# Two graph layers on one core: attention probabilities split in SBUF and transposed by the DMA queue

## What was changed

The probabilities are split into halves while they are still in SBUF, row-major (`p_hi`, `p_lo`, two slots each). Each half of each row tile (128x1024 fp16) is then transposed by a DMA issued from SyncE, straight into `pT_hi` and `pT_lo`. TensorE's transposes of P are gone. ScalarE makes the leaky relu in one parametric pass, reading the s2 rows from PSUM, where they stay; the copy of them, VectorE's leaky-relu pass and the factor-4 columns are gone. `score` has three slots instead of four. The loop over pairs is written out. SyncE's queue now also carries the transposes, between the loads and stores.

```diff
-RING = 4
+RING = 3
+P_RING = 2
...
-            with eng.Fori(0, PAIRS) as q:
-                run(q * 2 + 1, 1, q)
-                run(q * 2 + 2, 2, q)
-            run(B - 1, B - 1, 0)
-            run(B, B, 0)
+            for b in range(1, B + 1):
+                run(b, b, 0)
...
+            def transpose(src, dst, t, slot):
+                k = t // TK
+                sp.dma_start_transpose(dst[:, k, :, (t % TK) * P:(t % TK + 1) * P], src[:, slot]).then_inc(p_landed[slot], 16)
+
+            def transpose_p(b, t):
+                slot = t % P_RING
+                if t % TK == 0:
+                    wait(sp, v_done, GROUPS * (b - 1) + CT * (t // TK + 1))
+                sp.wait_ge(p_hi_made, NT * b + t + 1)
+                transpose(p_hi, pT_hi, t, slot)
+                sp.wait_ge(p_split, NT * b + t + 1)
+                transpose(p_lo, pT_lo, t, slot)
...
             load(2, 2)
...
+            for b in range(B):
+                transpose_p(b, 0)
+                transpose_p(b, 1)
+                if b >= 1:
+                    store_half(b - 1, 0)
+                for t in range(2, 5):
+                    transpose_p(b, t)
+                if b >= 1:
+                    store_half(b - 1, 1)
+                transpose_p(b, 5)
+                transpose_p(b, 6)
+                if b < B - 3:
+                    load(b + 3, b + 3)
+                transpose_p(b, 7)
...
-            def keep_s2(b, s):
-                wait(act, leaky, NT * b)
-                act.wait_ge(s2_done, b + 1)
-                act.activation(s2_rows[:], tr_ps[:, s % 2], ACT.Copy).then_inc(s2_made, 1)
-
             def relu(b, s, t):
...
-                wait(act, p_tr, NT * b + t + 1 - RING)
-                act.activation(score[:, t % RING], s2_rows[:], ACT.Relu, bias=s1_col4[:, s % 2, t:t + 1],
-                               scale=4.0).then_inc(relu_made, 1)
+                wait(act, p_split, NT * b + t + 1 - RING)
+                act.activation(score[:, t % RING], tr_ps[:, s % 2], ACT.Prelu, bias=s1_col[:, s % 2, t:t + 1],
+                               scale=1.0, alpha=SLOPE).then_inc(leaky, 1)
...
-            def hi_pT(b, s, t):
-                k = t // TK
-                if t % TK == 0:
-                    wait(act, v_done, GROUPS * (b - 1) + CT * (k + 1))
-                act.wait_ge(p_tr, NT * b + t + 1)
-                act.activation(pT_hi[:, k, :, (t % TK) * P:(t % TK + 1) * P],
-                               tr_ps[:, (s + t + 1) % 2].rearrange("p (j i) -> p j i", j=NT),
-                               ACT.Copy).then_inc(pT_hi_made, 1)
+            def hi_p(b, t):
+                slot = t % P_RING
+                act.wait_ge(p_made, NT * b + t + 1)
+                wait(act, p_landed[slot], 32 * ((NT * b + t) // P_RING))
+                act.activation(p_hi[:, slot], score[:, t % RING], ACT.Copy).then_inc(p_hi_made, 1)
...
             def mix_v(bb, s, g):
...
-                pe.wait_ge(pT_split, NT * bb + TK * (k + 1))
+                for slot in range(P_RING):
+                    pe.wait_ge(p_landed[slot], 32 * (NT * bb + TK * (k + 1)) // P_RING)
...
-            def transpose_p(b, s, t):
...
-                for j in range(NT):
-                    mm = pe.transpose(tr_ps[:, (s + t + 1) % 2, j * P:(j + 1) * P],
-                                      score[:, t % RING, j * P:(j + 1) * P], ident[:])
-                mm.then_inc(p_tr, 1)
...
-            def leaky_relu(b, s, t):
-
-                dve.wait_ge(relu_made, NT * b + t + 1)
-                dve.scalar_tensor_tensor(score[:, t % RING], s2_rows[:], s1_col[:, s % 2, t:t + 1], score[:, t % RING],
-                                         ALU.add, ALU.add).then_inc(leaky, 1)
...
-            def lo_pT(b, s, t):
-                k = t // TK
-                cols = slice((t % TK) * P, (t % TK + 1) * P)
-                dve.wait_ge(pT_hi_made, NT * b + t + 1)
-                dve.scalar_tensor_tensor(pT_lo[:, k, :, cols], tr_ps[:, (s + t + 1) % 2].rearrange("p (j i) -> p j i", j=NT),
-                                         1.0, pT_hi[:, k, :, cols], ALU.mult, ALU.subtract).then_inc(pT_split, 1)
+            def lo_p(b, t):
+                slot = t % P_RING
+                dve.wait_ge(p_hi_made, NT * b + t + 1)
+                dve.tensor_tensor(p_lo[:, slot], score[:, t % RING], p_hi[:, slot], ALU.subtract).then_inc(p_split, 1)
```

More of the change, by code:

```diff
@@ L53 @@
 CUT = NT // ADJ_CUTS
-PAIRS = 3
 def two_layers(nc, x, adj, w0, bias, w1, a, beta, out):
@@ L83, in two_layers @@
         score = sb("score", [P, RING, N], F32)
-        s2_rows = sb("s2_rows", [P, N], F32)
+        p_hi = sb("p_hi", [P, P_RING, N], F16)
+        p_lo = sb("p_lo", [P, P_RING, N], F16)
         elu_neg = sb("elu_neg", [P, ELU_RING, C], F32)
@@ L115, in two_layers @@
         s1_col = sb("s1_col", [P, 2, NT], F32)
-        s1_col4 = sb("s1_col4", [P, 2, NT], F32)
         s2_col = sb("s2_col", [P, NT], F32)
         dots_out = sb("dots_out", [P, 2, C], F32)
-        max5 = sb("max5", [P, NT], F32)
+        row_max = sb("row_max", [P, NT], F32)
         neg_max = sb("neg_max", [P, NT], F32)
@@ L123, in two_layers @@
         inv_sum = sb("inv_sum", [P, 2, NT], F32)
-        ones = s2_rows[:, 0:P]
+        ones = elu_pos[:, 0, 0:P]
         w0_raw = score[:, 0, 0:CT * C].rearrange("p (k c) -> p k c", k=CT)
@@ L150, in two_layers @@
             sem, ("bn2", "stats2", "norm2_step", "norm2", "h2_made", "h2_hi_made", "h2_split"))
[L151 to L154, removed]
+        dots, s2_done = map(sem, ("dots", "s2_done"))
+        leaky, masked, neg_max_made, exp_made, beta_ready, p_made = map(
+            sem, ("leaky", "masked", "neg_max_made", "exp_made", "beta_ready", "p_made"))
+        p_hi_made, p_split = map(sem, ("p_hi_made", "p_split"))
+        p_landed = [sem(f"p_landed_{slot}") for slot in range(P_RING)]
         v_done, v_hi_made, v_split, p1_done = map(sem, ("v_done", "v_hi_made", "v_split", "p1_done"))
@@ L211, in has_next, with has_norm @@
         def has_next(s): return s < B - 1
-        def has_norm(s): return s < B - 1
+        def has_norm(s): return s < B - 2
         block = ctx.enter_context(nc.Block())
@@ L228, in load, with store_half @@
                 sp.dma_start(xin[:, s % 2], of(x_rows, b)).then_inc(x_loaded[s % 2], 16)
[L230 to L234, removed]
-            load(2, 2)
[L237 to L248, removed]
+            def transpose(src, dst, t, slot):
[9 more added lines that the diff above has]
+                transpose(p_lo, pT_lo, t, slot)
+            def store_half(b, k):
+                sp.wait_ge(out_made, ELU_RING + NT * b + TK * (k + 1))
+                sp.dma_start(out_rows[b][:, k * TK:(k + 1) * TK],
+                             xmid[:, b % 2, k * TK:(k + 1) * TK]).then_inc(out_stored[b % 2][k], 16)
+            load(2, 2)
+            for b in range(B):
[12 more added lines that the diff above has]
+                transpose_p(b, 7)
+            for k in range(NK):
+                store_half(B - 1, k)
             for parity in range(2):
@@ L377, in _ @@
                 act.wait_ge(adj_loaded[cut], 16)
-                if cut >= 2:
-                    act.wait_ge(deg_even, cut - 1)
-                act.activation(score[:, 2 + cut % 2], adj_rows[:, even], ACT.Copy,
+                wait(act, deg_even, cut)
+                act.activation(score[:, 2], adj_rows[:, even], ACT.Copy,
                                accum_out=deg[:, even:even + 1]).then_inc(deg_even, 1)
@@ L418, in hi_2 @@
                 act.activation(h2_hi[:, s % 2, t], h2_f32[:, t], ACT.Copy).then_inc(h2_hi_made, 1)
-            def keep_s2(b, s):
-                wait(act, leaky, NT * b)
-                act.wait_ge(s2_done, b + 1)
-                act.activation(s2_rows[:], tr_ps[:, s % 2], ACT.Copy).then_inc(s2_made, 1)
             def relu(b, s, t):
                 if t == 0:
-                    act.wait_ge(dots4, NK * b + NK)
-                    act.wait_ge(s2_made, b + 1)
-                wait(act, p_tr, NT * b + t + 1 - RING)
-                act.activation(score[:, t % RING], s2_rows[:], ACT.Relu, bias=s1_col4[:, s % 2, t:t + 1],
-                               scale=4.0).then_inc(relu_made, 1)
+                    act.wait_ge(dots, 2 * NT * (b + 1))
+                    act.wait_ge(s2_done, b + 1)
+                wait(act, p_split, NT * b + t + 1 - RING)
+                act.activation(score[:, t % RING], tr_ps[:, s % 2], ACT.Prelu, bias=s1_col[:, s % 2, t:t + 1],
+                               scale=1.0, alpha=SLOPE).then_inc(leaky, 1)
             def exp(b, s, t):
@@ L436, in exp @@
                 act.activation(score[:, t % RING], score[:, t % RING], ACT.Exp, bias=neg_max[:, t:t + 1],
-                               scale=SLOPE, accum_out=row_sum[:, s % 2, t:t + 1]).then_inc(exp_made, 1)
-            def hi_pT(b, s, t):
-                k = t // TK
-                if t % TK == 0:
```

(87 more changed lines are left out.)

## The program it belongs to

```python
h = relu(layernorm(x))
x = x + norm_adj @ (h @ W0) + bias          # layer 0, per batch
h = relu(layernorm(x))
hw = h @ W1                                  # layer 1, per batch
s1, s2 = hw @ a1, hw @ a2
e = leaky_relu(s1[:, None] + s2[None, :], 0.2) * adj
att = softmax(e, axis=1)
x = x + elu(att @ hw + beta * hw)
```

## Where the time went without the edit

| | |
|---|---|
| time, median of 3 | 622.07 us (621.65 to 622.31) |
| span of the profiled execution | 620.5 us |
| TensorE matmul busy | 522.2 us (84%) |
| VectorE busy | 534.2 us (86%) |
| ScalarE busy | 412.8 us (67%) |
| GpSimd busy | 286.0 us (46%) |
| DMA queue of SyncE | 22.02 MB, 10.5% of 16 engines' span |
| chain that ended last, by engine | VectorE 56%, issue 16%, TensorE 11%, ScalarE 8%, GpSimd 6% |

### Profiler output for the unedited kernel

One profiled execution on the slowest core, in us unless ns is written; L12 is line 12 of the kernel. 1 busy time (PEld: TensorE's weight loads), 2 busy tenths in 40 slices (PEclk: granted clock), 3 DMA queues, 4 the chain that ended last, 5 costly groups with the idle time before them and its releaser, 6 DMA issues.

```text
span 620.5 us, 9378 instructions
## 1 busy us (share of the span) xinstructions
PE 522.2 (84%) x2956; PEld 311.8 (50%) x2956; DVE 534.2 (86%) x1177; ACT 412.8 (67%) x645; POOL 286.0 (46%) x327
## 2 busy tenths in 40 slices
PE   2688839598989899959998899969998899858894
PEld 2544425255555455525555556535654555544552
DVE  3855797989999998979999998979999999979961
ACT  2654465767587686767497677747697668768752
POOL 0435172257535663565436653566345653533311
PEclk9999869799999899998999899989999999968999
DMA  9300200020102010020003000021003000000021
GB/s 317 131 1 1 69 0 2 0 69 2 34 1 72 31 36 2 34 69 1 34 0 102 0 34 1 34 69 34 0 0 102 0 34 1 34 2 34 2 68 34
DMA packets 20290, 23.06 MB, mean 37 GB/s; under 512 B 1184, under 2 KB 19232, under 8 KB 20256
## 3 DMA queue, kind: packets, MB, share of 16 engines
q1 hardware_dynamic: 18896, 22.02, 10.5%
q10 hardware_dynamic: 1360, 0.66, 0.4%
HBM read 14.29 MB, written 8.39 MB: 37 GB/s over the span
## 4 chain that ended last, share of the span: by engine, by line
DVE 56%; issue 16%; PE 11%; ACT 8%; POOL 6%; DMA 2%; DVEq 1%; POOLq 0%; ACTq 0%; SPq 0%
DVE score L829 12%; DVE score L823 10%; DVE dots_out L814 7%; DVE pT_lo L850 5%; DVE xmid L797 3%; ACT h_f L411 3%; DVE elu_neg L867 3%; DVE st L801 3%; DVE st L746 2%; POOL sc L291 2%; PE mix_ps L556 2%; PE mix_ps L558 2%; PE mix_ps L557 2%; DVE u_lo L855 2%; DMA adj_rows<-in_adj 2%
## 5 line engine op out<-in xcount | busy, mean ns | idle before, releaser
L317 POOL TENSOR_TENSOR xmid<-xmid,elu_neg 128x256 f32<-128x256 f32 x64 | 68.6, 1087 | 102.0 <-DVE elu_neg L867 102.0
L556 PE MATMUL mix_ps<-adjT_hi,h_hi 128*128 128x512 f16 x256 | 98.3, 384 | 13.9 <-POOL h_lo L301 12.6
L556 PE MATMUL mix_ps<-pT_hi,h_hi 128*128 128x512 f16 x256 | 98.8, 386 | 11.1 <-issue 7.4
L436 ACT ACTIVATE score<-score,neg_max 128x1024 f32<-128x1024 f32 x64 | 73.4, 1147 | 47.0 <-DVE neg_max L832 47.0
L557 PE MATMUL mix_ps<-pT_lo,h_hi 128*128 128x512 f16 x256 | 98.8, 386 | 0.0
L558 PE MATMUL mix_ps<-pT_hi,h_lo 128*128 128x512 f16 x256 | 98.5, 385 | 0.0
L557 PE MATMUL mix_ps<-adjT_lo,h_hi 128*128 128x512 f16 x256 | 98.5, 385 | 0.0
L558 PE MATMUL mix_ps<-adjT_hi,h_lo 128*128 128x512 f16 x256 | 98.3, 384 | 0.0
L823 DVE SCALAR_TENSOR_TENSOR score<-s_rows,s_col,score 128x1024 f32<-128x1024 f32 x64 | 89.6, 1400 | 5.3 <-ACT score L431 5.3
L829 DVE CUSTOM_DVE_ANT_0 score<-score,adj_rows 128x1024 f32<-128x1024 f32 x64 | 86.9, 1358 | 4.9 <-DVE score L823 4.6
L850 DVE SCALAR_TENSOR_TENSOR pT_lo<-tr_ps,pT_hi 128x1024 f16<-128x1024 f32 x64 | 77.6, 1213 | 11.8 <-ACT pT_hi L444 11.8
(11 more groups left out here) (87 smaller groups left out, 1015.5 us busy)
## 6 DMA issues: line engine op xcount, KB each, us to landing
xin<-in_x SPq DMA_DIRECT2D x9, 1024.0 KB, 5.5
out_x<-xmid SPq DMA_DIRECT2D x16, 512.0 KB, 2.9
adj_rows<-in_adj SPq DMA_DIRECT2D x4, 1024.0 KB, 12.7
score<-in_L_gnn_weight ACTq DMA_DIRECT2D x1, 256.0 KB, 5.1
score<-in_L_gnn_W ACTq DMA_DIRECT2D x1, 256.0 KB, 8.4
bias_rows<-in_L_gnn_bias ACTq DMA_DIRECT2D x1, 128.0 KB, 14.1
a_cols<-in_L_gnn_a ACTq DMA_DIRECT2D x1, 2.0 KB, 13.0
beta_col<-in_L_gnn_beta ACTq DMA_DIRECT2D x1, 0.5 KB, 14.5
```

The costliest lines, as they stand in the source:

```text
L317: pool.tensor_tensor(xmid[:, s % 2, t], xmid[:, s % 2, t], elu_neg[:, t % ELU_RING], ALU.add).then_inc(out_made, 1)
L436: act.activation(score[:, t % RING], score[:, t % RING], ACT.Exp, bias=neg_max[:, t:t + 1], scale=SLOPE, accum_out=row_sum[:, s % 2, t:t + ...
L556: pe.matmul(dst, left[0], right[0], start=first, stop=False)
```

## Measured

The kernel now needs 3.9% more time.

The changed kernel takes 645.74 us (643.54 to 647.02, 4 executions) against 621.86 us before (4 executions): ratio 1.0387, 95% interval 1.0364 to 1.0411. It is slower by 24 us, where a gain of 59 us was forecast; the time itself lies near the upper end of the stated range.

A forecast was written before the change was run, and what follows sets the result against it. The prediction took VectorE and TensorE, nearly full in each 72 us batch, as the bound, with floors of about 53 and 54 us after the change. It summed 622 - 64 + 5 = about 563 us, range 528 to 650 us.

The forecast's parts named there:

- VectorE loses 11.7 us a batch: Leaky-relu pass leaves VectorE: 1.46 us each, 8 times a batch, 11.7 us; the low-half subtraction stays at 1.21 us.
- TensorE loses 8.4 us a batch: TensorE's transposes of P go: 64 a batch, at 8.8 us for 67, about 8.4 us.
- the floor falls with it: Busy time left in a batch of 72 us: TensorE about 54 us, VectorE about 53 us.
- 8 of the 11.7 us a batch remain: Steady batches: 8 us a batch counted as gained rather than 11.7, so 8 x 8 = 64 us off.
- The allowance: Reason for 8 us, not 11.7: engines feed each other, some 8 us idle will not vanish, score has three slots for four.
- the queue had room for 16 transfers: One queue gains 16 transposing transfers of 256 KB a batch; at 2.9 us they take 46 us, hidden under 60.
- a transposing transfer of 256 KB costs no more than a plain one of 512 KB: Each added transfer in the queue was priced at 2.9 us, the landing time of plain 512 KB transfers.
- The named way to a slower kernel: Each transposing transfer holds the queue 5.5 us, 16 take 88 us and set the batch: near 750 us; slower given 0.27.
- 5 us lost at the end: Kernel's end: the last transposed tile waits for a DMA, adding some 5 us back.

## Afterwards

### Why the prediction was wrong

The main cause: the change took two pieces of slack away with the work it removed. The ring of score tiles shrank to three slots, each now held until VectorE has subtracted the low half (what the fp16 high half leaves of a probability), and ScalarE waited 108.2 us for a free slot, where such a wait was at most 1.2 us before. And the previous batch's first store was placed behind the transposes of tiles 0 and 1 in SyncE's list, which runs in order, and VectorE waited 27.4 us for it, where the trace before has no wait for a store. With a fourth slot alone the changed kernel took 602.6 us, with the store moved ahead alone 618.2 us, with both 575.1 us, against 645.7 us as it stands and 621.9 us before. The two are worth 43.1 and 27.5 us, and together 70.7 us, of the 83 us by which the forecast of 563 us was missed; the other 12 us stand between that forecast and the 575.1 us. That 645.7 us lies inside the stated range of 528 to 650 us is luck: no term of the sum made the kernel slower by a wait of this kind.

The account by runs:

| step | us | difference |
|---|---|---|
| before (on the chip of the next row) | 621.3 | |
| loop written out, a useless ninth layer norm and load gone with it | 616.2 | -5 |
| and one-pass leaky relu, TensorE still transposing | 570.9 | -45 |
| and all of the change, but with four slots and the store ahead | 575.1 | +4 |
| the change as made: three slots, the store behind transposes | 645.7 | +71 |

Point by point:

- Forecast that VectorE loses 11.7 us a batch: near as work, half as much in time. VectorE's busy time fell by 79 us in all, 9.9 us a batch. In time the one-pass leaky relu alone, in the kernel before with its loop written out, brought 45 us, 5.7 us a batch. The likely reason for less than its length is that TensorE then set the pace: it was 70% of the chain in that kernel.
- Forecast that TensorE loses 8.4 us a batch and that the floor falls with it: the transposes went, but TensorE's busy time fell by only 31.8 us, 4.0 us a batch, since its other products ran longer (one group of them 363 ns each after 291, with a mean granted clock of 0.889 after 0.951). With a fourth slot and the store ahead it fell by 59.2 us, 7.4 us a batch. In time it was worth nothing: with these two repairs, taking the transposes off TensorE gave 575.1 us where leaving them there, with the one-pass leaky relu alone, gave 570.9 us (ratios 0.9251 and 0.9185, intervals apart). By their chains the limit was TensorE's own work in the one, and in the other a relay between VectorE, ScalarE, TensorE and the queue, in which each waits for another's result. This pair also differs in where the s2 rows lie and in three tiles kept in fp16; that was not taken apart.
- Forecast that 8 of the 11.7 us a batch remain, because "score has three slots for four" and idle time will not vanish: this is the term that failed. It put the lost slot, and all else that would not vanish, at 3.7 us a batch. The fourth slot alone was worth 43.1 / 8 = 5.4 us and the store's place 27.5 / 8 = 3.4 us, and the relief itself brought 5.7 us and not 11.7. So the batch became about 3 us longer, where 8 us off were forecast. The allowance looked neither at who frees a slot nor at what stands ahead of that instruction: before, a slot came free when TensorE had transposed the tile; afterwards it came free at the low half, and for tile 2 that stands in VectorE's order behind a block that may itself wait. Counted in the profiled executions from the start of ScalarE's leaky relu to the end of what frees the slot, a slot was held 17.9 us in the mean before and 19.9 us after (tiles 0 to 2: 4.5, 3.5 and 5.7 us longer). How the 43.1 us divide between the missing slot and the later release no run shows. Moving the low half of tile 2, with the mask of tile 4 and the beta of tile 3, ahead of that block, with three slots, took ScalarE's wait from 108 to 66 us and 11.7 us off the time (634.0 us), but it took VectorE's wait for the store from 27.4 to 3.7 us as well.
- The store: not in the sum at all. The forecast asked whether the queue had room for 16 transfers, and it had; it did not ask what else stood in the same list, in which order, and who waits for that. In one batch, around 300 us of the trace, the store's data was ready 10.8 us before its turn came.
- Forecast that a transposing transfer of 256 KB costs no more than a plain one of 512 KB, 2.9 us, and hides: right in the main, 3.2 us measured, and TensorE waited only 10.2 us in all for transposed tiles. ScalarE waited 6.8 us for a transfer to free one of the two slots of the high half; that ring was not changed in any run. The named way to a slower kernel, a queue blocked by transfers of 5.5 us each, did not happen. The kernel became slower by another road.
- Forecast of 5 us lost at the end, where the last transposed tile waits for a DMA: the size is close, the reason only in part. From the last batch's spreading of s2 to the end it takes 75.5 us instead of 68.2 us, 7.3 us more, and with the two repairs 68.9 us, where the kernel before with the one-pass leaky relu alone takes 61.9 us. Up to that point the kernel with the two repairs, without TensorE's transposes, is 3.8 us ahead of this one (501.1 against 504.9 us); what it gains there it loses at the end. In the changed kernel's last batch the chain holds one transfer, of 3.66 us, and what waited for it was ScalarE's next high half; TensorE waited 1.0 us. What makes up the rest was not taken apart.
- The lower clock is not a cause of its own. TensorE's mean granted clock fell from 0.951 to 0.889, and the profile shows TensorE waiting for halves that ScalarE and VectorE made late. With the fourth slot and the store ahead, and nothing done for the clock, it was 0.943; whatever the clock cost beyond that is inside the 70.7 us.

### What to carry to other kernels

When a change moves a step off one engine, list for each buffer who frees it now, where that instruction stands in its engine's order, and what stands ahead of it; a ring that was one slot shorter and freed later cost 43 us here, nearly all of the 45 us that the removed pass had brought. A queue that runs in order is an engine: a short store behind a transfer that waits for data inherits that wait, though the queue is mostly idle. And work taken off an engine that feeds on the others pays only up to the next limit: look at what the chain consists of once the first gain is taken, before paying for the second. A run that moves one instruction to test one wait can remove another wait too: read all the waits of that run before calling it a test.

### What the runs showed of the hardware

Transposing transfers moved at about half the rate of plain ones. The page after gives SyncE's queue 54.54 MB and 38.8% of 16 engines' span; the kernel with the one-pass relu alone, which has the same plain traffic, gives it 20.97 MB and 10.9%:

```profile
q1 hardware_dynamic: 153024, 54.54, 38.8%
```
```profile
q1 hardware_dynamic: 17856, 20.97, 10.9%
```

If the plain traffic takes as long in both, the difference is 33.57 MB in 0.388 x 645.1 - 0.109 x 566.8 = 188.5 us of all 16 engines, 178 GB/s or 1.47 us for each of the 128 transfers; the plain traffic alone runs at 20.97 MB in 61.8 us, 339 GB/s. The transposes are 135,168 packets, 1,056 a transfer, of 248 bytes in the mean. The Trainium skill ("Advanced Engine Details and Errata", section X-Bar Transpose (TRN2)) calls transposing DMAs as fast as regular ones, at 350 to 400 GB/s; here the measurement disagrees by a factor of two, though a landing time of 3.2 us hid it. Each also held SyncE's queue for 1.23 us to issue, at the median, where a store took 0.4 to 0.6 us.

ScalarE's parametric pass cost no more than the plain relu: with the one-pass leaky relu alone 1.15 us for 128x1024 from SBUF, after 1.14 us for the relu before, and 1.11 us from PSUM in the changed kernel.
